# Shift rows issued behind the stack load in an attention stage's DMA order

## The chip, the cores and the metric
The kernel runs on one core of one Trainium2 chip. The metric is the device time of one execution in microseconds (us); lower is better. The program has TensorE (the matmul engine, PE), VectorE (DVE), ScalarE (ACT), GpSimd (POOL) and SyncE (SP), which here issues the DMA transfers.

## What is computed
Eight layers over x of shape (4, 1024, 128), each of the form x = x + layer(layernorm(x)). Three of them are attention over heads, and the change touches only these: layer 2 and layer 4 ("nested", 8 heads of width 16) and layer 3 ("wide", 16 heads of width 8). The others are a causal attention, a kernel attention, two mixtures of experts and a recurrent layer. What matters of the reference is the attention of layer 3 (layer 2 and 4 have other projections and the same middle):

```python
scores = jnp.einsum("bqhd,bkhd->bhqk", q, k)
attn = jax.nn.softmax(scores, axis=-1)
out = jnp.einsum("bhqk,bkhd->bqhd", attn, v).reshape(B, S, D)
```

## The kernel before
Each heads layer has three stages: projections, which write the parts of q and k to DRAM; `attend_stage`; and an output stage. A group is 4 heads of one sequence, so nested has `hd.total` = 8 groups and wide 16. For each group `hd.load(sp, n)` (L388) brings the stacked parts of q and k from DRAM into one of three slots of `q_stack` and `k_stack`: 10 transfers (L396, L400) of 1.5 MB together in nested, 18 of 0.75 MB in wide. Loads 0 and 1 are made ahead of the stage, load 2 at its start.

`attend_stage` works in units: a unit u is one group and one half of its 1024 queries, so there are 16 units in nested, 32 in wide and 16 in nested again. Unit u uses slot `u // 2 % 3`. A softmax needs the maximum of each row first:

- *Scores* (`scores`, L825): 16 pairs of matmuls per unit into two pairs of banks. DVE takes the row maxima (L729) and makes of them the negative maximum in two bf16 parts (L736 to L740). PE turns these shifts (L834), ACT copies them to `shift_rows` (L786), and SP writes them by four small transfers, `shift_load(u)` (L711), as two more rows under the heads' rows of `q_stack`.
- *Shifted scores* (`shifted_scores`, L855): 32 matmuls per unit, keys by queries, with the maximum subtracted by the two extra rows. ACT takes the exponential (L779), and PE multiplies with the values (`mix_values`, L868: 8 matmuls for each half of the queries).

PE's order is written out by hand. One step is a score pair, two shifted scores and one half of a mixing; a unit has 16 steps, two for each key tile `kt`. In unit u the steps of `kt` 0 to 3 make scores of unit u+1, those of `kt` 4 to 7 scores of unit u+2. Shifted scores run three ahead (`RING`), so that number 31 of unit u-1 and number 0 of unit u are issued one after the other in the first step of `kt` 7 of unit u-1. Number 0 waits:

```python
if n == 0:
    pe.wait_ge(shift_in, (u + 1) * SHIFT_LOADS)
```

`shift_in` counts the shift transfers; `shifted` counts the shifted scores done. ACT makes `shift_rows` of unit u in `kt` 5 of unit u-1. The load of a slot that PE has just left waits for `shifted` at u*32, when all shifted scores of unit u-1 are done. PE waits for loads only by `qk_in`, at the first score of an even unit (L814).

Of the kernel before, what the change touches and what calls it, by code (L numbers as in the profile page):

```python
# [649 lines left out]
def attend_stage(core, hd):  # L650
# [30 lines left out]
    def slot(u):  # L681

        return u // 2 % SLOTS
# [5 lines left out]
    with ExitStack() as ctx:  # L689
# [9 lines left out]
        with nc.Block() as block:  # L699

            @block.sync
            def _(sp):
                def shift_load(u):

                    qc = u % 2
                    sp.wait_ge(shift_copied, u + 1)
                    for part in range(2):
                        for h in range(hd.per_tile):
                            row = h * hd.span + hd.rows + part
                            heads = slice(part * G + h, part * G + G, hd.per_tile)  # L710
                            sp.dma_start(hd.plain(q_stack[row:row + 1, slot(u), :, qc * T2:(qc + 1) * T2]),  # L711
                                         hd.plain(shift_rows[heads, qc, :])).then_inc(shift_in, 16)

                sp.wait_ge(hd.parts_out, 32 * hd.parts * B)
                hd.load(sp, 2)
                for u in range(UNITS):
                    shift_load(u)
                    if u >= 2 and u % 2 == 0 and u // 2 + 2 < hd.total:

                        sp.wait_ge(shifted, u * ITEMS)  # L720
                        hd.load(sp, u // 2 + 2)

            @block.vector
            def _(dve):
# [255 lines left out]
def heads_layer(core, name, heads, w, masked, kind):  # L980

    with ExitStack() as ctx:
        hd = Heads(core, ctx, name, heads, kind)
        project_stage(core, hd, w, masked)
        attend_stage(core, hd)
        output_stage(core, hd, masked)
# [1167 lines left out]
```

## Time and profile before

| | us |
|---|---|
| median of 3 runs | 3607.13 |
| lowest and highest | 3604.45, 3611.18 |
| the profiled execution's own time | 3604.45 |
| its span in the profile | 3602.8 |
| PE busy | 3054.4 (85%) |
| DVE busy | 2798.3 (78%) |
| ACT busy | 1866.2 (52%) |
| mean granted TensorE clock | 0.873 of full |

Busy shares are averages over stages with different limits; the three `attend_stage` runs stand between about 275 and 657, 781 and 1467, and 1605 and 1990 us. The granted clock is the share of 2.4 GHz that TensorE was given: 1.00 is 2.4 GHz, 0.50 is 1.2 GHz. A mean between the two over a window tells when in the window it changed. In a window a number of us is followed by the count of instructions, as (x12). The DMA share is the mean busy share of the core's 16 DMA engines.

### The profile page before, as it was taken

Reading aid. Unit: us, or ns where it says so; the run is one execution under the profiler, and the core shown is the slowest. Engines: PE = TensorE matmul, PEld = TensorE weight load, DVE = VectorE, ACT = ScalarE, POOL = GpSimd, SP = SyncE. Lnnn points to the kernel's source line nnn. Section 1 sums busy time; section 2 is a strip of 40 time slices with the busy share of each in tenths; the row PEclk is TensorE's granted clock in tenths of the full one; section 3 lists DMA queues with packets and bytes.
Section 4 is the critical chain, followed back from the end, with each engine's and each line's share of the span. In section 5 each row is a group of like instructions: output and inputs, shape, how many; then the busy total and the mean of one; then the engine's idle time right before and its main releaser. Section 6 shows DMA issues by size and latency. Waiting matters only on the chain. (4 is left out here: it accounts for less than half of the span.)

```text
span 3602.8 us, 56234 instructions
## 1 busy us (share of the span) xinstructions
PE 3054.4 (85%) x19914; PEld 1759.3 (49%) x19914; DVE 2798.3 (78%) x4370; ACT 1866.2 (52%) x3233; POOL 442.8 (12%) x495
## 2 busy tenths in 40 slices
PE   6758999649999999669999799769998777669998
PEld 4533444322333333333444567557776455557776
DVE  5658999389999999358997244489998776779998
ACT  2214888318889889316888121134443544324443
POOL 0150000230000000330000001122222000122222
PEclk9957999769999999758999588779998888769999
DMA  0042220030000010051220100111110000101111
GB/s 26 5 106 56 40 37 2 13 88 19 19 19 19 19 28 2 17 130 24 37 37 2 25 1 0 48 28 44 45 45 30 1 0 0 48 22 47 44 44 55
DMA packets 70168, 114.65 MB, mean 32 GB/s; under 512 B 13360, under 2 KB 29776, under 8 KB 69968
## 3 DMA queue, kind: packets, MB, share of 16 engines
q1 hardware_dynamic: 69968, 111.97, 13.1%
q8 instruction: 127, 2.08, 0.2%
q14 instruction: 73, 0.60, 0.1%
HBM read 85.72 MB, written 25.43 MB: 31 GB/s over the span
## 5 line engine op out<-in xcount | busy, mean ns | idle before, releaser
L729 DVE TENSOR_REDUCE nested_a_halves<-banks 128x2 f32<-128x1024 f32 x512 | 617.8, 1223 | 66.2 <-PE banks L825 63.6
L729 DVE TENSOR_REDUCE wide_a_halves<-banks 128x2 f32<-128x1024 f32 x512 | 593.8, 1218 | 33.0 <-PE banks L825 33.0
L779 ACT ACTIVATE nested_a_p<-banks 128x512 f32<-128x512 f32 x1024 | 552.8, 598 | 115.2 <-PE banks L855 91.1
L779 ACT ACTIVATE wide_a_p<-banks 128x512 f32<-128x512 f32 x1024 | 554.1, 598 | 45.1 <-PE banks L855 33.8
L1652 ACT ACTIVATE mix_e_h<-banks,mix_b_folded 128x512 f32<-128x512 f32 x512 | 352.9, 689 | 392.7 <-PE banks L1665 384.0
L1616 DVE TENSOR_TENSOR mix_e_h_low<-mix_e_h,mix_e_h_high 128x512 fp32r<-128x512 f32 x512 | 463.9, 906 | 17.5
L868 PE MATMUL banks<-nested_a_p,nested_values 128*32 128x256 f32 x4096 | 325.8, 397 | 0.0
L868 PE MATMUL banks<-wide_a_p,wide_values 128*32 128x256 f32 x4096 | 321.4, 392 | 0.0
L825 PE MATMUL banks<-nested_k_stack,nested_q_stack 48*128 48x512 f32 x1024 | 271.8, 526 | 38.7 <-DVE nested_a_halves L729 21.3
L855 PE MATMUL banks<-nested_q_stack,nested_k_stack 50*128 50x512 f32 x1024 | 251.4, 420 | 10.8 <-ACT nested_a_p L779 10.0
L855 PE MATMUL banks<-wide_q_stack,wide_k_stack 50*128 50x512 bf16 x1024 | 223.7, 381 | 22.6 <-ACT wide_a_p L779 19.4
L825 PE MATMUL banks<-wide_k_stack,wide_q_stack 48*128 48x512 bf16 x1024 | 205.9, 398 | 28.1 <-DVE wide_a_halves L729 18.1
L1665 PE MATMUL banks<-mix_x_high,mix_w_high 128*128 (+1 forms) x512 | 205.8, 402 | 25.1 <-PEq L1379 25.1
L1614 DVE CAST mix_e_h_high<-mix_e_h 128x512 fp32r<-128x512 f32 x512 | 214.2, 418 | 7.8 <-ACT mix_e_h L1652 7.4
L825 PEld LDWEIGHTS banks<-nested_k_stack,nested_q_stack 48*128 48x128 f32 x1024 | 102.6, 197 | 239.2 <-issue 177.5
L1640 POOL TENSOR_TENSOR mix_e_total<-mix_e_total,mix_e_part 128x512 f32<-128x512 f32 x112 | 156.5, 1397 | 502.5 <-DVE mix_e_part L1600 502.2
L1676 PE MATMUL banks<-mix_e_h_high,mix_w_high 128*128 128x512 f32 x512 | 210.9, 412 | 1.1
L1665 PE MATMUL banks<-mix_x_low,mix_w_high 128*128 (+1 forms) x512 | 204.2, 399 | 0.0
L1665 PE MATMUL banks<-mix_x_high,mix_w_low 128*128 (+1 forms) x512 | 204.1, 399 | 0.0
L1676 PE MATMUL banks<-mix_e_h_high,mix_w_low 128*128 128x512 f32 x512 | 202.8, 396 | 0.0
L1676 PE MATMUL banks<-mix_e_h_low,mix_w_high 128*128 128x512 f32 x512 | 202.7, 396 | 0.0
L855 PEld LDWEIGHTS banks<-nested_q_stack,nested_k_stack 50*128 50x128 f32 x1024 | 134.2, 191 | 64.9 <-ACT nested_a_p L779 44.3
(367 smaller groups left out, 4472.0 us busy)
## 6 DMA issues: line engine op xcount, KB each, us to landing
mix_e_gate<-mix_gates_t SPq DMA_DIRECT2D x128, 256.0 KB, 3.0
nested_q_stack<-nested_q_parts SPq DMA_DIRECT2D x96, 128.0 KB
nested_q_parts<-nested_p_q_cut SPq DMA_DIRECT2D x16, 512.0 KB
nested_k_parts<-nested_p_k_cut SPq DMA_DIRECT2D x16, 512.0 KB
nested_k_stack<-nested_k_parts SPq DMA_DIRECT2D x32, 256.0 KB
wide_q_stack<-wide_q_parts SPq DMA_DIRECT2D x192, 32.0 KB
nested_k_stack<-nested_k_parts SPq DMA_DIRECT2D x32, 128.0 KB
mix_w_w<-L_ffn_w_t SPq DMA_DIRECT2D x2, 2048.0 KB, 9.7
```

The costliest lines, as they stand in the source:

```text
L729: dve.tensor_reduce(halves[:, half, i, 2 * a:2 * a + 2], bank[:, at:at + 2, :], AX, ALU.max).then_inc(maxed, 1)
L779: act.activation(p[:, kt % 4, j, :], bank[:, ST + n % RING, :], ACT.Exp, scale=scale).then_inc(probs, 1)
L825: last = pe.matmul(bank[:, at + h, :], q_stack[rows, slot(u), slab, q_at:q_at + P], k_stack[rows, slot(u), slab, half * BANK:(half + 1) * ...
L855: pe.matmul(bank[:, ST + n % RING, :], k_stack[rows, slot(u), slab, kt * P:(kt + 1) * P], q_stack[rows, slot(u), slab, u % 2 * T2:(u % 2 + ...
L868: last = pe.matmul(bank[32 * j:32 * j + 32, MIX, cols], hd.values[:, u // 2, kt, 32 * j:32 * j + 32], p[:, kt % 4, j, cols], start=(kt == ...
L1614: dve.tensor_copy(h_parts[0][:, slot, :], h[:, slot, :]).then_inc(high_cut, 1)
L1616: dve.tensor_tensor(h_parts[1][:, slot, :], h[:, slot, :], h_parts[0][:, slot, :].bitcast(F32), ALU.subtract).then_inc(cut, 1)
L1640: pool.tensor_tensor(total[:], total[:], part[:, e % 2, :], ALU.add).then_inc(summed, 1)
L1652: act.activation(h[:, s % RING, :], bank[:, HID + s % 4, :], ACT.Gelu, bias=mx.b1[:, s:s + 1]).then_inc(active, 1)
L1665: last = pe.matmul(bank[:, HID + s % 4, :], mx.w1[a][:, e, c * P:(c + 1) * P], mx.x_parts[b][:, bass.ds(it * BANK, BANK)], start=(n == 0), ...
L1676: last = pe.matmul(bank[:, OUT + e % 2, :], mx.w2[a][:, s % STEPS, :], h_parts[b][:, s % RING, :], start=(c == 0 and n == 0), stop=(c == H ...
```

## The change
In SP's loop over units, `shift_load(u)` stood ahead of the wait and the load that even units make, and now stands behind them. No instruction is added, dropped or resized, and no semaphore changes its count. Units without a load (u = 0, all odd ones, and the last even ones) keep their order.

```diff
                 for u in range(UNITS):
-                    shift_load(u)
                     if u >= 2 and u % 2 == 0 and u // 2 + 2 < hd.total:
 
                         sp.wait_ge(shifted, u * ITEMS)
                         hd.load(sp, u // 2 + 2)
+                    shift_load(u)
```

## Rows read from the trace of the kernel before

**Rows 1.** Windows, two units each: PE, PEld, DVE, ACT, POOL, granted clock, DMA share, GB/s.
```profile
324.50:368.50 44.00, 43.05 (x408) 18.32 (x400) 40.82 (x43) 36.67 (x69) 0.00 (x0) 1.00 0.25 38
...
903.00:944.00 41.00, 38.92 (x402) 12.64 (x400) 38.90 (x43) 36.73 (x69) 0.00 (x0) 1.00 0.07 21
```

**Rows 2.** SP's own waits: line, releaser, us in total, times, longest.
```profile
SPq L396 <- PE banks L855: 70.5, 23, 3.4
```

**Rows 3.** Timeline, PE at a boundary of nested and one of wide (start, us).
```profile
350.84 0.89 PE L855 MATMUL banks<-nested_q_stack,nested_k_stack 50*128 50x512 f32 x2
...
851.23 0.37 PE L855 MATMUL banks<-wide_q_stack,wide_k_stack 50*128 50x512 bf16 x1 [0.16 <-ACT wide_a_p L779]
```

**Rows 4.** Timeline, SP in nested: unit 0, and around a load.
```profile
298.22 2.54 SPq L711 DMA_DIRECT2D nested_q_stack<-nested_a_shift_rows  x4
...
345.45 2.36 SPq L711 DMA_DIRECT2D nested_q_stack<-nested_a_shift_rows  x4
351.27 0.32 SPq L396 DMA_DIRECT2D nested_k_stack<-nested_k_parts  x1
...
355.37 0.42 SPq L400 DMA_DIRECT2D nested_q_stack<-nested_q_parts  x1
```

**Rows 5.** Timeline, SP in wide: first and last group of one load.
```profile
851.10 0.31 SPq L396 DMA_DIRECT2D wide_k_stack<-wide_k_parts  x1
...
857.00 0.36 SPq L400 DMA_DIRECT2D wide_q_stack<-wide_q_parts  x1
```

**Rows 6.** Windows around a shift load and two loads (columns as in rows 1).
```profile
348.50:351.00 2.50, 2.50 (x27) 0.98 (x23) 2.47 (x3) 2.19 (x5) 0.00 (x0) 1.00 0.00 0
...
351.27:362.62 11.35, 11.04 (x105) 4.59 (x105) 9.95 (x9) 9.33 (x18) 0.00 (x0) 1.00 0.95 139
...
362.50:363.00 0.50, 0.50 (x10) 0.16 (x3) 0.50 (x1) 0.50 (x2) 0.00 (x0) 1.00 0.28 33
...
851.10:859.10 8.00, 7.32 (x77) 2.30 (x80) 7.09 (x7) 6.90 (x13) 0.00 (x0) 1.00 0.45 98
```

**Rows 7.** DMA issues: count, KB each, us from issue to landing.
```profile
mix_w_scale<-L_ffn_expert_ln_scale_t SPq DMA_DIRECT2D x2, 4.0 KB, 2.0
...
lin_bq<-L_attn_a_bq SPq DMA_DIRECT2D x1, 4.0 KB, 6.1
```

**Rows 8.** Window in which PE does nothing, ahead of the wide attention.
```profile
706.00:710.00 4.00, 0.00 (x0) 0.00 (x0) 4.00 (x3) 0.00 (x0) 4.00 (x1) 0.93 0.57 180
```

**Rows 9.** Windows, L868 alone (8 per step): PE, PEld, clock, DMA.
```profile
310.90:319.50 8.60, 4.32 (x32) 0.80 (x32) 0.50 0.01 2
358.50:363.50 5.00, 2.56 (x32) 0.63 (x32) 1.00 0.87 115
813.60:817.60 4.00, 2.16 (x16) 0.40 (x16) 0.50 0.00 0
857.90:863.45 5.55, 3.19 (x40) 0.79 (x40) 1.00 0.11 16
```

**Rows 10.** Unit 0: first L855 (timeline), and the clock's rise (windows).
```profile
304.21 1.05 PE L855 MATMUL banks<-nested_q_stack,nested_k_stack 50*128 50x512 f32 x3
...
320.00:321.00 1.00, 1.00 (x12) 0.30 (x4) 0.90 (x4) 0.77 (x2) 0.00 (x0) 0.84 0.00 0
...
809.31 1.06 PE L855 MATMUL banks<-wide_q_stack,wide_k_stack 50*128 50x512 bf16 x3
...
818.00:819.00 1.00, 1.00 (x12) 0.11 (x4) 0.55 (x1) 0.83 (x2) 0.00 (x0) 0.67 0.00 0
...
1633.77 1.05 PE L855 MATMUL banks<-nested_q_stack,nested_k_stack 50*128 50x512 f32 x3
...
1654.00:1657.00 3.00, 3.00 (x31) 1.32 (x23) 1.93 (x3) 2.18 (x6) 0.00 (x0) 0.84 0.01 1
```

**Rows 11.** Window in the mixture stage: PE begins after a stop.
```profile
2391.00:2396.00 5.00, 4.55 (x12) 3.62 (x13) 2.11 (x5) 2.99 (x4) 0.00 (x0) 0.54 0.61 123
```

**Rows 12.** The page's costliest groups: count, busy us, mean ns, idle before.
```profile
L729 DVE TENSOR_REDUCE nested_a_halves<-banks 128x2 f32<-128x1024 f32 x512 | 617.8, 1223 | 66.2 <-PE banks L825 63.6
```

## The prediction
> **What bounds the kernel now.** I read the change against one stage, the attention over heads, which runs three times ("nested" twice, "wide" once). The busy time by windows comes first [rows 1]: two units of nested take 44.0 us, with the matmul engine busy 43.05 us and the vector engine 40.80; two units of wide take 41.0 us with 38.92 and 38.89. All matmuls stand in one hand-written order on one engine, so a wait in that order is a wait of the stage unless the vector or scalar engine has stored work to spend; the reader should see that the matmul engine has only 0.95 and 2.08 us of idleness per pair to give back. Next comes the DMA queue's own list of waits [rows 2]: in 23 cases SP stood 3.1 us on average (70.5 / 23) before the first transfer of `hd.load`, and the releaser was the matmul engine at L855. So the load's condition is the later of the two that SP meets, and its transfers start when the condition falls, in whatever order SP reaches it. The timelines of SP and of the matmul engine [rows 3 to 5] then say what is late after the swap.
>
> **The change, part by part.** Nothing is added or removed; at each even unit u with a load still to make, the four transfers of `shift_load(u)` (L711) move behind the wait and the transfers of `hd.load`. Nested makes 8 loads in all, three of them ahead of the loop, so u = 2, 4, ..., 10: 5 boundaries, twice = 10. Wide has 16: u = 2 to 26, 13 boundaries. 10 + 13 = 23, the count of [rows 2].
>
> *Load transfers.* They start when they did (SP had been idle for 3.1 us). Gain and loss: nothing.
>
> *Shift transfers.* Before, nested issues them at 345.45 us, while unit u-1 is at its sixth key tile, and the load from 351.27 to 355.79 [rows 4]. The wait is for `shifted` at u*32, that is the last shifted scores of unit u-1. The next instruction of its kind on the matmul engine, `shifted_scores(u, 0)`, waits for `shift_in`, which these four transfers complete. The matmul engine runs the two back to back: one L855 group of two from 350.84 on is exactly that pair [rows 3]. After the change the first is the start of the load, the second needs what is issued behind the load. Queued behind that wait are all later scores, the mixing of values and the turning of shifts; the vector engine gets no scores, the scalar engine none after three exponentials. There is no deadlock, as the first of the pair does not need the transfer. Nothing hides this.
>
> *Length of the stall, wide.* Issue of the load takes 857.36 - 851.10 = 6.26 us [rows 5]. Then a shift load by itself: issue of the first to landing of the last. In nested it was issued at 345.45 and its last bytes moved before 348.5 [rows 4, 6], 3.0 us later; landing follows by an unseen completion. Lower bound 3.0 us; upper bound 6.0 us, since in unit 0 the issue began at 298.22 and the matmul that waits for it ran at 304.21 [rows 4, 10]. The last of four is issued about 1.8 us after the first, and a lone 4 KB transfer lands 2.0 us after its issue [rows 7]; I take 1.8 + 2.0, rounded up, as 4.0. Stall = 6.3 + 4.0, less 0.1 since the next matmul began 0.13 us after the load's issue [rows 3, 5] = 10.2 us; bounds 9.2 and 12.2.
>
> *Length of the stall, nested.* Issue takes 4.52 us, so without a queue 4.5 + 4.0 = 8.5. But the load's bytes keep the DMA engines 95% busy from 351.27 to 362.62, with the last of them before 363.0 [rows 6]. A 4 KB transfer issued behind four of 512 KB landed after 6.1 us where a lone one took 2.0 [rows 7]. So I take the end of the data at 11.3 us plus 1.0 for completion (4.0 - 3.0 above) = 12.3; bounds 8.5 and 14.3.
>
> In wide the DMA engines are busy only 45% in the same stretch [rows 6], so some of them are idle; the rows do not say on which the shift rows lie. The Trainium skill ("DMA: Bandwidth & Descriptors", section "Why a DMA increments its semaphore by 16 and not by 1") says that a transfer issued from SP uses the lowest-numbered engines, as many as divide the slowest dimension of both sides; a shift transfer, with 2 there, would lie on two that also carry the load. By that rule the nested stall is the 12.3 taken; if these two were free, it would be 8.5 and the sum 38 us lower.
>
> *Given back.* While the engine stands, the vector and scalar engines clear what they hold, so the small waits at the boundary vanish. Of 0.95 and 2.08 us of idleness per pair I take 0.5 for each boundary; bounds nothing and all of it.
>
> *Clock after the stall.* Elsewhere the matmul engine did nothing from 706 to 710 us, and the mean granted clock of these 4 us is 0.93: it fell to half ahead of their end [rows 8]. A stop of 10 to 12 us is some three times as long, so each boundary restarts at 1.2 GHz instead of 2.4. The price per step (one score pair, two shifted scores, one mixing: 8 L868 matmuls): nested 8.60 / 4 = 2.15 us at half clock, 5.00 / 4 = 1.25 at full; wide 4.00 / 2 = 2.00 and 5.55 / 5 = 1.11 [rows 9]. So 42% and 44.5% of the time at half clock is lost. How long it lasts I read from each stage's unit 0, which starts at half clock [rows 10]: nested, dense work from 304.21 and the clock up at 320.3 (a slice mean of 0.84 is full for 0.68 of it) = 16.1 us; nested again 1633.77 to 1655.0 = 21.2; wide 809.31 to 818.7 = 9.4. Loss: 18.6 x 0.42 = 7.8 us, and 9.4 x 0.445 = 4.2. Bound below: nothing (if it stays up), and by the quickest rise I found, in the mixture stage, dense from 2391.45 and up at 2395.6 [rows 11], 4.2 us, so 1.8 and 1.9. Bound above: the clock stays down until the next stall. I take the values of unit 0, because they have the same instructions.
>
> **Sum.** Nested: 10 x (12.3 + 7.8 - 0.5) = 196. Wide: 13 x (10.2 + 4.2 - 0.5) = 181. Together +377 us on the profiled execution's 3604.45, so 3981.5. The median of the runs is 2.7 above that execution: 3984 us, 10% slower.
>
> **Rivals.**
> *The clock comes back fast.* For: [rows 11]. Against: unit 0 of all three stages took two to five times as long, with the engine fully occupied. 10 x (12.3 + 1.8 - 0.5) + 13 x (10.2 + 1.9 - 0.5) = 136 + 151 = 287: 3894.
> *The shift rows do not queue behind the nested load.* For: wide shows idle DMA engines. Against: in nested nearly all are busy, and small transfers behind large ones landed late [rows 7]. 377 - 38: 3946. The Trainium skill ("DMA: Bandwidth & Descriptors", section "Queues, rings and completion order") speaks for this one in part: completion is not first-in-first-out for an issuing engine, so a copy that uses few DMA engines is not held by the others.
> *The clock never comes back between stalls.* 32 steps per pair: 10 x (12.3 + 32 x 0.90 - 0.5) + 13 x (10.2 + 32 x 0.89 - 0.5) = 406 + 496: about 4510. Against: it came back in each unit 0.
> *No change.* It would need `shift_in` to be wanted 10 us later than I read, or the vector engine to hold 10 us of scores. Its two pairs of banks hold two reductions of 1.2 us [rows 12]. 3607.
> *Faster.* Mechanism: SP's 2.36 us of shift issue stand ahead of every load, and a load that starts earlier ends a wait for `qk_in`. It decides only if SP reached the load's condition late, and it stood 3.1 us on average; and the load for slot u/2+2 is first read in unit u+2, half-way, some 55 us after its issue. Price at best 23 x 2.36 = 54: 3553.
>
> **From this to the numbers.** Stall with a slow return of the clock 0.62 (3984, own range 3925 to 4050: below, completion straight after the last byte, 16.1 us at half clock in nested and all idleness given back, 10 x (11.3 + 6.8 - 0.95) + 13 x (9.2 + 4.2 - 2.08) = 319; above, 10 x (14.3 + 8.9) + 13 x (12.2 + 4.2) = 445); fast return 0.20; no queueing 0.08; clock down throughout 0.05; no change 0.03; faster 0.02. The range from 3870 to 4090 holds the first three with their bounds and leaves out about 0.1 and some tails. About 0.2% is what a measurement of this kernel can tell from no change; by the cases: faster 0.02, same 0.03, slower 0.95.
>
> **What would show it.** SP: at each of 23 boundaries L711 starts right behind the last L400, with no wait of its own. Matmul engine: idle of about 12 us (nested) and 10 us (wide) before one L855, released by a DMA or put down to nothing. Clock: half in the slices behind each, for 15 to 20 us in nested and about 9 in wide. The 41 other units should keep their 22.0 and 20.5 us each, and all other stages their times. I am wrong in size if the return of the clock differs, and wrong in kind if the idle stretches are missing.

## The result and the profile after

The changed kernel took 3963.25 us (median of 4 runs, 3937.68 to 3967.83) against 3609.15 us before (4 runs): +354 us, a ratio of 1.0965 with a 95% interval of 1.0915 to 1.1016. The forecast was 3984 us within 3870 to 4090. The profiled execution, on which all rows below rest, took 3942.5 us with a span of 3940.8, so 338 us above the span of before.

The page's costliest groups of the changed kernel show where it went (count, busy us, mean ns, idle time before them and what ended most of it):

```profile
L729 DVE TENSOR_REDUCE nested_a_halves<-banks 128x2 f32<-128x1024 f32 x512 | 617.7, 1222 | 237.2 <-PE banks L825 234.0
...
L855 PE MATMUL banks<-nested_q_stack,nested_k_stack 50*128 50x512 f32 x1024 | 265.2, 445 | 144.2 <-DMA nested_q_stack<-nested_a_shift_rows 134.8
L855 PE MATMUL banks<-wide_q_stack,wide_k_stack 50*128 50x512 bf16 x1024 | 233.9, 399 | 149.2 <-DMA wide_q_stack<-wide_a_shift_rows 129.5
```

L729's work is what it was [rows 12], but it now stands idle for 237.2 us in nested instead of 66.2. Both L855 groups wait for the shift rows, which release nothing in the kernel before's list of waits; its two groups were:

```profile
L855 PE MATMUL banks<-nested_q_stack,nested_k_stack 50*128 50x512 f32 x1024 | 251.4, 420 | 10.8 <-ACT nested_a_p L779 10.0
L855 PE MATMUL banks<-wide_q_stack,wide_k_stack 50*128 50x512 bf16 x1024 | 223.7, 381 | 22.6 <-ACT wide_a_p L779 19.4
```

The changed kernel's list of waits (us in total, times, longest) gives the count:

```profile
PE banks L855 <- DMA nested_q_stack<-nested_a_shift_rows: 134.8, 10, 14.1
PE banks L855 <- DMA wide_q_stack<-wide_a_shift_rows: 129.5, 13, 10.5
```

That is 13.5 us at each of 10 boundaries in nested and 10.0 us at each of 13 in wide. SP's timeline at a boundary of each, with the first and last transfer of the load and the shift transfers behind it, answers to [rows 4, 5]:

```profile
351.86 0.32 SPq L396 DMA_DIRECT2D nested_k_stack<-nested_k_parts  x1
...
355.96 0.42 SPq L400 DMA_DIRECT2D nested_q_stack<-nested_q_parts  x1
356.43 2.37 SPq L711 DMA_DIRECT2D nested_q_stack<-nested_a_shift_rows  x4
...
933.21 0.32 SPq L396 DMA_DIRECT2D wide_k_stack<-wide_k_parts  x1
...
939.10 0.30 SPq L400 DMA_DIRECT2D wide_q_stack<-wide_q_parts  x1
939.44 2.39 SPq L711 DMA_DIRECT2D wide_q_stack<-wide_a_shift_rows  x4
```

And the matmul engine's timeline behind the two stops:

```profile
365.14 0.79 PE L855 MATMUL banks<-nested_q_stack,nested_k_stack 50*128 50x512 f32 x1 [13.31 <-DMA nested_q_stack<-nested_a_shift_rows]
365.86 1.08 PE L868 MATMUL banks<-nested_a_p,nested_values 128*32 128x256 f32 x8
...
370.18 1.81 PE L868 MATMUL banks<-nested_a_p,nested_values 128*32 128x256 f32 x16
371.92 0.50 PE L825 MATMUL banks<-nested_k_stack,nested_q_stack 48*128 48x512 f32 x2
...
943.01 0.60 PE L855 MATMUL banks<-wide_q_stack,wide_k_stack 50*128 50x512 bf16 x1 [9.83 <-DMA wide_q_stack<-wide_a_shift_rows]
```

Windows over two units of nested (to be held against [rows 1]), over the load's bytes, over the end of them, and over the half clock behind the stop (columns as in [rows 1]):

```profile
345.50:405.70 60.20, 45.99 (x401) 19.02 (x401) 40.81 (x43) 36.79 (x69) 0.00 (x0) 0.86 0.18 28
...
351.90:363.00 11.10, 0.00 (x0) 0.00 (x0) 0.96 (x1) 0.57 (x1) 0.00 (x0) 0.62 0.94 142
363.00:363.50 0.50, 0.00 (x0) 0.00 (x0) 0.00 (x0) 0.00 (x0) 0.00 (x0) 0.50 0.22 16
363.50:364.00 0.50, 0.00 (x0) 0.00 (x0) 0.00 (x0) 0.00 (x0) 0.00 (x0) 0.50 0.09 8
...
364.90:371.60 6.70, 6.46 (x41) 2.28 (x41) 2.45 (x2) 2.28 (x4) 0.00 (x0) 0.50 0.00 0
```

The trace's single packets show the queue. In nested the four shift transfers are issued 4.6 us after the load's first, their own bytes begin to move only after 10.6 to 11.8 us and are done after 11.8 to 12.9, while the load's last bytes are done after 11.3 to 12.0. In wide they are issued after 6.2 to 7.0 us and begin to move 1.2 to 2.0 us later, much as in the kernel before (1.2 us behind the issue at 345.45).

Two units take 60.2 us instead of 44.0. A handy measure of one boundary is the interval from one copy of the shifts to the next (L786 on the scalar engine), which happens once per unit:

```profile
345.45 0.59 ACT L786 ACTIVATE nested_a_shift_rows<-banks 8x512 fp32r<-8x512 f32 x1 [0.17 <-PE banks L834]
383.66 0.59 ACT L786 ACTIVATE nested_a_shift_rows<-banks 8x512 fp32r<-8x512 f32 x1 [0.18 <-PE banks L834]
405.65 0.59 ACT L786 ACTIVATE nested_a_shift_rows<-banks 8x512 fp32r<-8x512 f32 x1 [0.17 <-PE banks L834]
```

With a load it is 38.21 us here, without one 21.99. I call them loaded and plain intervals. Over the whole trace the 10 loaded intervals of nested average 39.2 us (nine from 37.5 to 39.2 and one of 46.0) against 22.0 plain, and wide's 13 average 32.75 against 20.5: 10 x 17.2 + 13 x 12.25 = 331 us. The other 7 us of the span's 338 lie in other stages and were not followed.

### The profile page after: what moved, and what is told of

It reads as the page before. It is cut to its first block and busy times, and to the rows that moved or that the text cites. A ratio compares the mean times of both kernels' runs of the same rounds, so it can differ in the third digit from the quotient of the medians.

```text
span 3940.8 us, 56234 instructions
## 1 busy us (share of the span) xinstructions
PE 3134.1 (80%) x19914; PEld 1771.7 (45%) x19914; DVE 2798.9 (71%) x4370; ACT 1870.5 (47%) x3233; POOL 443.1 (11%) x495
## 5 line engine op out<-in xcount | busy, mean ns | idle before, releaser
L729 DVE TENSOR_REDUCE nested_a_halves<-banks 128x2 f32<-128x1024 f32 x512 | 617.7, 1222 | 237.2 <-PE banks L825 234.0
L729 DVE TENSOR_REDUCE wide_a_halves<-banks 128x2 f32<-128x1024 f32 x512 | 594.7, 1217 | 191.0 <-PE banks L825 190.8
L855 PE MATMUL banks<-nested_q_stack,nested_k_stack 50*128 50x512 f32 x1024 | 265.2, 445 | 144.2 <-DMA nested_q_stack<-nested_a_shift_rows 134.8
L855 PE MATMUL banks<-wide_q_stack,wide_k_stack 50*128 50x512 bf16 x1024 | 233.9, 399 | 149.2 <-DMA wide_q_stack<-wide_a_shift_rows 129.5
L868 PE MATMUL banks<-nested_a_p,nested_values 128*32 128x256 f32 x4096 | 350.9, 424 | 0.0
L868 PE MATMUL banks<-wide_a_p,wide_values 128*32 128x256 f32 x4096 | 341.4, 413 | 0.0
L825 PE MATMUL banks<-nested_k_stack,nested_q_stack 48*128 48x512 f32 x1024 | 282.4, 546 | 38.2 <-DVE nested_a_halves L729 19.8
L855 PEld LDWEIGHTS banks<-nested_q_stack,nested_k_stack 50*128 50x128 f32 x1024 | 139.8, 203 | 202.1 <-DMA nested_q_stack<-nested_a_shift_rows 139.2
```

Of the source, the lines that this page charges most:

```text
L729: dve.tensor_reduce(halves[:, half, i, 2 * a:2 * a + 2], bank[:, at:at + 2, :], AX, ALU.max).then_inc(maxed, 1)
L825: last = pe.matmul(bank[:, at + h, :], q_stack[rows, slot(u), slab, q_at:q_at + P], k_stack[rows, slot(u), slab, half * BANK:(half + 1) * ...
L855: pe.matmul(bank[:, ST + n % RING, :], k_stack[rows, slot(u), slab, kt * P:(kt + 1) * P], q_stack[rows, slot(u), slab, u % 2 * T2:(u % 2 + ...
L868: last = pe.matmul(bank[32 * j:32 * j + 32, MIX, cols], hd.values[:, u // 2, kt, 32 * j:32 * j + 32], p[:, kt % 4, j, cols], start=(kt == ...
```

## The experiments

All medians are of timed runs beside runs of the kernel before on the same chip; intervals are at 95%. Loaded intervals and waits are from each run's own trace.

**Wait without the load ahead of it.** `loads` stands for the condition under which an even unit makes a load.

```diff
-    sp.wait_ge(shifted, u * ITEMS)
-    hd.load(sp, u // 2 + 2)
-shift_load(u)
+    sp.wait_ge(shifted, u * ITEMS)
+shift_load(u)
+if loads:
+    hd.load(sp, u // 2 + 2)
```

> SP waits for the slot as in the changed kernel, but issues the four shift transfers ahead of the load. Theory (the stall is the time from the slot's release to the landing of the shift rows): matmul engine idle 3.5 to 4.5 us at each of 23 boundaries, released by the shift transfers; if the clock stays up, 23 x (4.0 - 0.4) = +83 us over the kernel before; if it falls to half as in the changed kernel (3 to 4 us lost each in nested, 2.6 in wide), +150. Rival (the wait for the slot itself costs, whatever is behind it): most of the changed kernel's +354 us stays, over +280.

3758.67 us, ratio 1.0424 (1.0399 to 1.0449): +151 us. Its list of waits (the line has moved by one):

```profile
PE banks L856 <- DMA wide_q_stack<-wide_a_shift_rows: 45.1, 13, 3.5
...
PE banks L856 <- DMA nested_q_stack<-nested_a_shift_rows: 35.5, 10, 3.6
```

3.5 us at every boundary, in both stages: this is the shift transfers with no load ahead of them (4.0 was estimated). The clock fell all the same at all 23 boundaries. Behind the stop it stayed down for 3.8 to 6.7 us in wide and 5.9 to 8.9 us at nine of nested's boundaries; at the tenth it stayed down for 27.5 us, with an interval of 35.9 instead of 28.5. The rival falls: the wait for the slot costs 151 us, and the other 203 us come from the load ahead of the shift rows.

**Tiny loads.**

```diff
-    hd.load(sp, u // 2 + 2)
+    hd.load(sp, u // 2 + 2, 64)   # columns of each row
```

> The changed kernel's order and number of transfers, but each transfer of a load inside the loop moves only 64 of the 1024 columns of its rows (the rest of the stacks keeps old data, so this leaves out most of the loading). Theory (nested's shift rows queue behind the load's bytes, wide's only behind its issue): nested's stall falls from about 13.3 to about 8.5 us, wide's stays within 0.7 of 10.0; total +290 to +310 us over before. Rival (SP's issue time alone sets both): nested's stall stays at 13, total +354. Rival (bytes set both): wide falls by over 2 us too, total below +270.

3888.26 us, ratio 1.0774 (1.0750 to 1.0798): +281 us.

```profile
PE banks L855 <- DMA wide_q_stack<-wide_a_shift_rows: 128.4, 13, 10.7
...
PE banks L855 <- DMA nested_q_stack<-nested_a_shift_rows: 81.2, 10, 8.1
```

Nested falls from 13.5 to 8.1 us, wide stays at 9.9 (10.0 with full loads). So in nested the bytes of the load are worth 5.4 us of each stall, and in wide nothing: there the issue of 18 transfers, 6.2 us, outlasts the bytes. Both rivals fall. The total is 10 us below the expected band.

**Shift rows between the halves of the load.**

```diff
-    hd.load(sp, u // 2 + 2)
-shift_load(u)
+    hd.load(sp, u // 2 + 2, 0)   # rows of the first head of a tile
+shift_load(u)
+if loads:
+    hd.load(sp, u // 2 + 2, 1)
```

> The shift transfers are issued between the two halves of the load. Theory: nested waits for half of the issue and half of the bytes, 5.7 + 2 = 7.5 us idle; wide for 3.1 + 4.0 = 7.1 us idle; with half clock behind each still: 10 x (7.5 + 3.5) + 13 x (7.1 + 2.6) - 9 = +227 us over before. Rival (the price is one per boundary, whatever the length of the stall): +354 as in the changed kernel.

3863.30 us, ratio 1.0717 (1.0682 to 1.0752): +256 us, where +227 was expected. The stall follows its length, so the rival falls. In wide it was 6.7 us (86.8 / 13), expected 7.1. In nested it was 9.1 (90.8 / 10), expected 7.5: with the second half's bytes following at once, the shift rows landed later than half of the load explains. At the first boundary their bytes had moved by 359.08, 7.3 us after the load's first issue, but the waiting matmul started only at 361.10. Why is not settled; the run on another queue below shows a delay beside the load's bytes too.

**Shift rows on another queue.** SP keeps the loads and no longer issues the shift rows.

```diff
+@block.gpsimd
+def _(pool):
+    ...
+    for u in range(UNITS):
+        if u >= 2 and u % 2 == 0 and u // 2 + 2 < hd.total:
+            pool.wait_ge(shifted, u * ITEMS)
+        shift_load(u)    # pool.dma_start
```

> The shift transfers are issued by GpSimd, so they go through another DMA queue than the loads, and in the 23 units with a load they wait for the same slot release; loads stay on SP. Theory A (nested's 13 us are the order of one queue: shift rows behind the load's bytes on the same ring): matmul idle at nested's loaded boundaries falls to 4 to 8 us, and wide's to 4 to 7 us. Theory B (whatever the queue, the DMA engines serve the backlog first): nested stays at 11 to 14 us, wide falls. Units without a load may wait a little too, if GpSimd's issue is slower than SP's.

One run, 3832.21 us.

```profile
PE banks L860 <- DMA nested_q_stack<-nested_a_shift_rows: 84.7, 10, 9.7
...
PE banks L860 <- DMA wide_q_stack<-wide_a_shift_rows: 75.7, 14, 6.6
```

Nested waits 8.5 us and wide 5.8 at its 13 boundaries (the 14th wait of the list is 0.4 us). It is neither theory: without the load's issue ahead, but beside its bytes, nested's shift rows need 8.5 us, where they need 3.5 with the load issued behind them. GpSimd's own issue takes 2.05 us for the four, no more than SP's, and its way to the DMA engines is not what is slow: the same run's median from issue to landing, in a unit of nested without a load and in one with a load, is

```profile
nested_q_stack<-nested_a_shift_rows POOLq DMA_DIRECT2D x4, 4.0 KB, 1.6
...
nested_q_stack<-nested_a_shift_rows POOLq DMA_DIRECT2D x4, 4.0 KB, 5.4
```

In wide it is 1.6 us without a load and 2.6 beside one. So the order in one queue is a part of nested's 13.5 us, and sharing the DMA engines with the load's bytes is another. The Trainium skill ("DMA: Bandwidth & Descriptors", section "Issuing engines are not separate DMA queues") says that transfers from any issuing engine run on the same 16 DMA engines and interleave there; 8.5 between 3.5 and 13.5 agrees.

**Filling the stall with matmuls of 50 rows.**

```diff
+    if u >= 2 and u % 2 == 0 and u // 2 + 2 < hd.total:
+        fill, slab = hd.rows_of(0, 2)
+        for _ in range(52 if hd.kind == F32R else 38):
+            pe.matmul(bank[:, ST, :], k_stack[fill, slot(u), slab, 0:P],
+                      k_stack[fill, slot(u), slab, 0:BANK], start=True, stop=True)
     pe.wait_ge(shift_in, (u + 1) * SHIFT_LOADS)
```

> The changed kernel with 52 (nested) or 38 (wide) matmuls of 512 columns added in front of the wait for the shift rows, into a bank that the next shifted scores overwrite. Theory (a boundary's price is the stall plus work at half clock): the clock stays at full, a pair of units with a load takes 44.0 + 13 = 57 us instead of 60.5 in nested and 41.0 + 9.8 = 51 instead of 53.4 in wide: about 70 us less than the changed kernel, +285 over before. Rival (the half clock costs nothing, since the other engines bound what follows): same as the changed kernel, +354. If the added matmuls outlast the transfers, more than +354.

3996.68 us, ratio 1.1071 (1.1044 to 1.1097): +389 us, slower than the changed kernel. The windows of one nested boundary say why. The added matmuls run from 354.1 to 372.2 without a gap:

```profile
354.00:358.00 4.00, 4.00 (x18) 3.17 (x18) 1.18 (x1) 0.64 (x2) 0.00 (x0) 1.00 0.74 143
358.00:360.00 2.00, 2.00 (x9) 1.63 (x8) 0.00 (x0) 0.00 (x0) 0.00 (x0) 0.81 1.05 125
360.00:372.00 12.00, 12.00 (x29) 9.18 (x28) 0.00 (x0) 0.00 (x0) 0.00 (x0) 0.50 0.48 64
```

The engine is busy all the time, and the granted clock falls from 2.4 to 1.2 GHz after 5 us of it. It fell so at all ten boundaries of nested, 2.7 to 5.8 us after the first added matmul. At half clock the 52 outlast the transfers. In wide the 38 added matmuls (bf16, 8.4 us) kept the clock at full to their end at 11 of 13 boundaries and lost it at two; then the engine stopped for 1.3 to 3.0 us and the clock fell at the 11 too. The run did not measure what it was for, but showed that a busy engine can lose the clock when its matmuls use 50 of the 128 rows, always in nested and seldom in wide.

**The same with all 128 rows, twice.**

```diff
-            pe.matmul(bank[:, ST, :], k_stack[fill, slot(u), slab, 0:P],
-                      k_stack[fill, slot(u), slab, 0:BANK], start=True, stop=True)
+            pe.matmul(bank[:, ST, :], k_stack[:, slot(u), 0, 0:P],
+                      k_stack[:, slot(u), 0, 0:BANK], start=True, stop=True)
```

> As the kernel with matmuls in front of the wait, but each uses all 128 rows of the array instead of 50, and there are 38 (nested, about 0.35 us each) and 46 (wide, 0.22 us each), so that they last as long as the stall. Theory (what let the clock fall in the first version was the few rows, and the half clock costs 3 to 4 us per nested and 2.6 us per wide boundary): the granted clock stays at 1.00 through the boundary, intervals with a load are 22.0 + 13.5 = 35.5 us in nested (38.4 in the changed kernel) and 20.5 + 10.3 = 30.8 in wide (32.8): total +285 to +300 over before. Rival (the clock falls whenever the vector and scalar engines wait, or half clock costs nothing): no better than the changed kernel, +354 or more.

With 38 and 46 of them: 3910.11 us, ratio 1.0818 (1.0783 to 1.0852): +298 us. Wide's loaded intervals are 30.6 us (30.8 expected), with the clock at 1.00. In nested the 38 were over after 8.9 us, the engine stopped for 4.7 us and the clock fell; seven intervals of 37 to 40 us, one of 43 and two near 46.6 remain.

> As the version with full-row matmuls in front of the wait, with 58 instead of 38 of them in nested (0.235 us each, so 13.6 us, as long as the stall; 38 lasted only 8.9 us and left 5 us of idleness). Theory (an intermission costs stall plus half clock): the clock stays at 1.00 in nested as it does in wide, nested's loaded intervals come down from 38.4 us to 22.0 + 13.5 = 35.5 to 36.5 and the outliers near 46 us vanish; total about +270 to +285 over before. Rival (in nested the clock falls for another reason than the stop): intervals of 38 us and more remain, +300 or more.

With 58 in nested: 3878.58 us, ratio 1.0749 (1.0721 to 1.0777): +273 us. Timeline, then windows, of one nested boundary:

```profile
359.77 13.44 PE L855 MATMUL banks<-nested_k_stack 128*128 128x512 f32 x58
373.45 0.50 PE L859 MATMUL banks<-nested_q_stack,nested_k_stack 50*128 50x512 f32 x1 [0.23 <-DMA nested_q_stack<-nested_a_shift_rows]
...
360.30:374.30 14.00, 13.77 (x66) 10.67 (x65) 0.57 (x1) 0.50 (x2) 0.00 (x0) 1.00 0.77 114
374.30:382.00 7.70, 7.39 (x69) 3.08 (x64) 6.13 (x6) 6.10 (x12) 0.00 (x0) 1.00 0.01 2
```

The clock is at full through the stall and behind it, at all 23 boundaries. Loaded intervals average 35.8 us in nested (35.3 to 36.9, no outlier) and 30.6 in wide. This parts the price of a boundary: stall 35.8 - 22.0 = 13.8 us and half clock 39.2 - 35.8 = 3.4 in nested; 30.6 - 20.5 = 10.1 and 32.75 - 30.6 = 2.15 in wide. (In wide the 46 added matmuls last 10.1 us themselves, as long as the transfers or a little longer.) The stall is 10 x 13.8 + 13 x 10.1 = 269 us, which the timed +273 confirms; the half clock is 10 x 3.4 + 13 x 2.15 = 62 us by the traces and 354 - 273 = 81 by the timed differences; the traced execution of the changed kernel was 21 us faster than its median.

**Wide alone.**

```diff
+if hd.kind == F32R:
+    shift_load(u)
 ...
-shift_load(u)
+if hd.kind != F32R:
+    shift_load(u)
```

> The changed order in wide alone; nested keeps the order of before. If the 23 boundaries add up, wide's 13 loaded intervals of 32.8 instead of 20.5 us give 13 x 12.3 = +160 us over before, and nested's intervals stay at 22.0. Rival (part of the loss is shared between the stages, such as a clock that stays low into the next one): less or more than +145 to +175.

3778.11 us, ratio 1.0488 (1.0462 to 1.0514): +172 us by the medians, 165 by the spans of the profiled executions. 13 loaded intervals average 32.75 us as in the full change, and nested's 22.0 are untouched. The boundaries add up.

**Why the clock came back sooner than in unit 0.** The forecast took the time at half clock from unit 0. Behind the changed kernel's stalls it was shorter: nested 6 to 9 us at nine boundaries and 28 at one, wide 4 to 8. Over nine traces (before, changed and seven experiments that leave unit 0 alone) it took in unit 0 12 to 34 us in nested and 9 to 12 in wide. Two runs put a stop ahead of unit 0 to see whether a stop is what makes the return quick.

```diff
+sp.wait_ge(shift_copied, 1)
+for i in range(6):    # 10 in the second
+    sp.dma_start(hd.plain(spare[:]), hd.k_parts[0, 0, 0, 0, 0:1, 0:64]).then_inc(spare_in, 16)
+    sp.wait_ge(spare_in, 16 * (i + 1))
 for u in range(UNITS):
     shift_load(u)
```

> The kernel before, with six small DMA transfers one after the other ahead of the first shift rows, so that the matmul engine stops for about 6 to 10 us between the first scores and unit 0's shifted scores. Theory A (the clock comes back late in unit 0 because of what unit 0's first steps are): time at half clock after the stop stays 9 to 21 us, as in before. Theory B (a full stop, and not the thin work at half clock ahead of unit 0, is what makes the return quick at a loaded boundary): 6 to 9 us, as at most boundaries of the changed kernel.

> As the version with six transfers, with ten: the matmul engine stops for about 14 to 18 us. Theory A: 9 to 21 us at half clock after it; theory B: 6 to 9 us. With the other run this gives six values.

Time at half clock after the stop: nested 14 and 18.5 us with six transfers, 34 and 38.5 with ten; wide 8.4 and 7.3. In nested the stop does not quicken it, and theory B falls there; in wide two values are too few. (The stops were 4.7 us and 9.4 us long in nested, shorter than expected.) Unit 0 of the first nested stage, with six transfers, as timeline and window:

```profile
310.33 1.22 PE L860 MATMUL banks<-nested_q_stack,nested_k_stack 50*128 50x512 f32 x3 [4.67 <-DMA nested_q_stack<-nested_a_shift_rows]
...
310.40:324.40 14.00, 14.00 (x71) 5.87 (x71) 8.27 (x7) 8.39 (x17) 0.00 (x0) 0.50 0.00 1
```

The engine is fully busy for 14 us at half clock. What boundaries have and unit 0 has not is the group of 16 L868 in a row, where the last mixing of the unit before is done at once: in the changed kernel it starts at 370.18 and the clock is back at 371.7 (rows above). In wide it starts 4.2 to 4.5 us behind the stop, and at 4 of 13 boundaries the clock was back before it. The last run breaks this group up.

```diff
-elif h == 0 and u:
-    for c in range(2):
-        mix_values(u - 1, TILES - 1, c)
+elif u:
+    mix_values(u - 1, TILES - 1, h)
```

> The changed kernel, with the two halves of a unit's last mixing in two steps instead of 16 L868 matmuls in a row. In the changed kernel's trace the clock of nested came back within 3 us of the start of those 16 at 9 of 10 loaded boundaries, 6 to 8 us after the stall, and where it did not, only some 28 us after; unit 0 has no such group and took 12 to 34 us. Theory (that dense group is what brings the clock back at a boundary of nested): without it the time at half clock after a stall rises from about 7 us to 12 to 35 us in nested, loaded intervals from 38.5 to 41 us or more, total at least 25 us over the changed kernel. Rival (the group is there by coincidence): 6 to 9 us and 38 to 39 us intervals as before, total +354 within 10.

4146.77 us, ratio 1.1479 (1.1429 to 1.1530): +542 us, 188 more than the changed kernel's +354. At one nested boundary:

```profile
375.72 0.79 PE L855 MATMUL banks<-nested_q_stack,nested_k_stack 50*128 50x512 f32 x1 [13.16 <-DMA nested_q_stack<-nested_a_shift_rows]
...
375.80:397.00 21.20, 20.72 (x109) 6.87 (x109) 9.88 (x9) 9.68 (x18) 0.00 (x0) 0.50 0.00 1
397.00:399.00 2.00, 2.00 (x18) 0.63 (x20) 1.90 (x5) 1.11 (x3) 0.00 (x0) 0.72 0.00 0
```

The stall is the same 13.5 us, and the half clock behind it lasts 22.4 us (375.7 to 398.1, by the mean of 0.72) instead of 6.6. Over nested's ten boundaries it lasts 20 us on average: 16 to 29 at seven, while at three the clock came back without the group after 6 to 8 us and was lost again within 4 us. Nested's loaded intervals are 41 to 48 us. Most of its plain ones grew from 22 to 29: in them the clock falls too, with no stop ahead but one wait of 0.78 us for the scalar engine, as here:

```profile
415.20:432.20 17.00, 17.00 (x98) 6.31 (x100) 10.35 (x13) 8.37 (x16) 0.00 (x0) 0.50 0.00 1
```

So in nested the dense group is what usually brings the clock back; the rival falls. Whether the plain units lose the clock by the missing group or by this wait, longer than any of theirs in the changed kernel (0.3 us), is not shown. In wide it is not shown: 8 of 13 boundaries still came back within 5.3 us, two at 5.5 and three took 15, 7.0 us on average instead of 5.6. Of the 204 us between the two traces 61 lie in nested's loaded intervals, 105 in its plain ones and 32 in wide, whose plain interval grew from 20.5 to 21.2 us; the rest lies elsewhere.

**A try at a faster kernel.** One 128-row matmul behind each of the 24 score pairs ahead of unit 0, in the kernel before.

```diff
+def fill(count):
+    for _ in range(count):
+        pe.matmul(bank[:, ST, :], k_stack[:, slot(0), 0, 0:P],
+                  k_stack[:, slot(0), 0, 0:BANK], start=True, stop=True)
 for m in range(PAIRS):
     scores(0, m)
+    fill(1)
```

> The kernel before, with one matmul of all 128 rows and 512 columns added behind each of the 24 score pairs that come before unit 0's shifted scores, into a bank not yet used. Theory (unit 0 of each attention stage runs 9 to 21 us at half clock, since the array is used with few rows and pauses before it; dense rows raise the clock early): the interval of unit 0 falls from 25.7, 21.7 and 27.8 us to about 21.8, 20.5 and 21.8, total 8 to 15 us (0.2 to 0.4%) less than before. Rival (the added matmuls delay the scores, which the vector engine waits for, as much as the clock gives): no change within 0.1% or slower.

3620.92 us, ratio 1.0028 (1.0010 to 1.0046): 9 us or 0.3% slower, and not the 8 to 15 us faster that were expected. The engine was then busy for 29.92 of the 30 us from 280 on, and the clock stayed at half: a 128-row matmul behind every score pair did not bring it back, and it delayed the scores. No version beat the kernel before.

## Why the prediction was right, and where it missed

*Place and count.* Held. 23 boundaries, with `shifted_scores(u, 0)` waiting for the shift rows at each; the load's start is unmoved, plain intervals are unmoved, and nothing hid the stall.

*Stall in wide, forecast 10.2 us.* Measured 10.0. The issue of the load is 6.19 us, and the tiny loads show that bytes play no part. The forecast's 4.0 us for the shift transfers was 3.8 here (10.0 - 6.2) and 3.5 in the run with the wait alone.

*Stall in nested, forecast 12.3.* Mis-sized by 1.2 us: it measured 13.5. The queue behind the bytes is real (8.1 without them). What the forecast left out is the shift rows' own bytes: at the boundary shown the load's last are done 11.5 us after its first issue, close to the 11.35 read, the shift rows' own 12.2 us after it, and the waiting matmul starts 1.1 us after that. Between 12.3 and 8.5 the rule of the Trainium skill ("DMA: Bandwidth & Descriptors", section "Why a DMA increments its semaphore by 16 and not by 1") spoke for 12.3, as the shift rows would lie on engines that also carry the load. In nested the trace agrees, as their bytes wait over 6 us behind their issue; wide cannot tell, as there the load's bytes are nearly over by the time.

*Given back, forecast 0.5 us per boundary.* Missed. With the clock held at full, a loaded interval grows by 13.8 and 10.1 us, no less than the stalls of 13.5 and 10.0. Nothing is given back, which was the lower bound. (The vector engine's time in [rows 1] is 40.82 and 38.90 us, where the prediction says 40.80 and 38.89; nothing hangs on it.)

*Half clock behind the stall, forecast 7.8 and 4.2 us.* This is the term that failed most: 3.4 and 2.15 measured, 62 us in all instead of 133. That the clock falls was right, and so was the price per step (2.16 us from one nested score pair to the next behind the stop, 2.15 forecast). The duration was wrong: I carried 18.6 and 9.4 us over from unit 0 because "they have the same instructions". They have not: the steps behind a boundary hold 16 L868 in a row, and breaking these up made nested's return as late on average as forecast (20 us against 18.6). Even for unit 0 the forecast rested on two values of nested, 16.1 and 21.2, out of a spread of 12 to 34. Why wide took 5.6 us on average and not 9.4 stays open. Boundary by boundary the "fast return" rival (1.8 and 1.9) is nearer to the measured prices than the forecast.

*The sum.* Stall less give-back was forecast at 10 x 11.8 + 13 x 9.7 = 244 us and measured 269; half clock at 133 and measured 62 in the trace. The two errors lie on opposite sides, so the total of 377 came nearer to the timed 354 than its terms deserve.

*What stays open.* The changed kernel's runs spread from 3938 to 3968 us, more than those of before. One late return of the clock in nested costs 7.5 us (46.0 - 38.5), so four more or fewer of them would do it; that was not shown, as one execution has a trace. Nor is it settled why one nested boundary in ten misses the return although its group of 16 is there, nor why three of ten come back early, if not for long, once the group is broken up.

## What to carry to other kernels

When small transfers that an engine waits for share a queue with large ones, price the whole issue time of what stands ahead (10 to 18 transfers of 0.3 to 0.45 us) and its bytes, and take the later: here bytes in nested, issue in wide. Before carrying a clock's recovery from one stretch to another, compare the matmuls of both, not only their busy share. To size such a term, fill the stall with full-row matmuls and time the difference.

## What the runs showed of the hardware

The granted clock does not follow the busy share of the matmul engine alone. At ten of ten nested boundaries it fell to 1.2 GHz 2.7 to 5.8 us into matmuls with 50 rows and no gap (in wide, with bf16, at two of 13). It held 2.4 GHz through 13.4 us of matmuls with 128 rows, ten times of ten. It stayed at 1.2 GHz for 12 to 38.5 us of fully busy steps, each of four matmuls with 48 or 50 rows and eight with 128 rows and only 32 columns of weights (128*32 in the rows). The Trainium skill ("TensorE: Matmul & The Clock Gate", section "HAM oscillation — how this bites in real kernels") says that waits for DMA drop the clock again and again, and the work behind each wait begins cold; the stalls here agree, down to 3.5 us long ones. The clock also fell without any wait, during the added matmuls with 50 rows.

In nested the matmul engine waited 3.5 us for the four shift transfers when they were issued first, 8.5 us when another engine issued them beside 1.5 MB of load, and 13.5 us when they were issued behind it.
